# Loads reordered, ffn weight folded beside k of block 1, gate product kept for two blocks, last block refilled

## The edit

The order of the loads becomes: two tiles of x, then Wq with the other two tiles of x between, Wk, the small lora tensors, the ffn weight, Wv, the masks. The stream takes Wq for blocks 0 and 1 and Wk for block 0 only; k of block 1 is done in units, with the lora products and the folds of the ffn weight between them. Ffn of block 0 precedes v of block 0, and ffn of block 1 is done during the attention of block 0. The gate product of the ffn (G) gets a second buffer. Block 6 has no ffn among its units; the last block does ffn of block 6, the output sums of block 6 and its own ffn. The last "y" is made in two halves, the last output units sum in the order of k outside, and their residual sums move from GpSimd to VectorE. ScalarE does one silu on a column at the start. The other lines of the diff adapt semaphores and bank numbers.

```diff
-    at = {i: [] for i in range(-1, 20)}
+    n = len(fill)
+    at = {i: [] for i in range(-1, n)}
     after_o = max(fill.index(("O", b - 1, 3)), 7)
-    after_f = fill.index(("F", b, 3))
+    after_f = fill.index(("F", b, 3)) if ("F", b, 3) in fill else 0
...
-    at[4] += [("qh", h)]
     at[5] += [("no", g)]
+    if t < NTILE:
+        at[3] += [("xst", t)]
+        at[5] += [("xn", t), ("xst", t + 1)]
+        at[6] += [("xn", t + 1)]
     at[after_o] += [("nt", g), ("s", h, 0)]
     at[after_o + 1] += [("s", h, 1), ("kt", h), ("y", g)]
     at[after_o + 2] += [("qkv", h), ("sv", h), ("kvm", h), ("ost", h), ("kvd", h + 1)]
     if t < NTILE:
-        at[5] += [("xst", t)]
-        at[6] += [("xn", t), ("xst", t + 1)]
-        at[8] += [("xn", t + 1)]
         at[max(after_f + 1, 9)] += [("xt", t)]
         at[max(after_f + 2, 12)] += [("xt", t + 1)]
-    last = max(after_o + 5, 13)
+    last = min(max(after_o + 5, 13), n - 3)
     at[last] += [("no", h), ("qh", g + 2)]
-    at[last + 1] += [("nt", h)]
-    at[last + 3] += [("y", h)]
+    at[last + 1] += [("nt", h), ("qh", h + 2)]
+    at[min(last + 3, n - 1)] += [("y", h)]
...
-          ("xst", 5), ("F", 0, 1), ("xn", 5), ("F", 0, 2), ("F", 0, 3), ("xt", 4), ("xt", 5)]
+    s = [("xst", 0), ("xst", 1), ("xn", 0), ("xt", 0), ("xn", 1), ("xt", 1)]
+
+    s += [("st", WQ, 0, 0), ("st", WQ, 1, 0), ("xst", 2), ("xn", 2), ("xt", 2), ("st", WQ, 2, 0),
+          ("xst", 3), ("st", WQ, 3, 0), ("xn", 3), ("xt", 3), ("st", WQ, 4, 0), ("st", WQ, 0, 1),
+          ("st", WQ, 1, 1), ("st", WQ, 5, 0), ("st", WQ, 2, 1), ("st", WQ, 3, 1), ("st", WQ, 6, 0),
+          ("st", WQ, 4, 1), ("st", WQ, 5, 1), ("st", WQ, 7, 0), ("st", WQ, 6, 1), ("st", WQ, 7, 1)]
+    s += [("st", WK, k, 0) for k in range(8)]
+
+    s += [("small",), ("K", 1, 0), ("lp", 0), ("lp", 1), ("K", 1, 1), ("lm", 0), ("lm", 1),
+          ("wf", 0, 0), ("wf", 0, 1), ("K", 1, 2), ("wf", 1, 0), ("wf", 1, 1), ("wf", 2, 0),
+          ("wf", 2, 1), ("K", 1, 3), ("t1", 0)]
+    for k in range(3, 8):
+        s += [("wf", k, 0), ("wf", k, 1)]
+    s += [("cast", WV, k) for k in range(8)]
+    s += four("F", 0) + [("qh", 0), ("kvd", 0), ("qh", 1)] + four("V", 0)
+
+    s += [("s", 0, 0), ("V", 1, 0), ("s", 0, 1), ("kt", 0), ("V", 1, 1), ("gd", 0, 0), ("qkv", 0),
+          ("sv", 0), ("kvm", 0), ("ost", 0), ("kvd", 1), ("V", 1, 2), ("gd", 0, 1), ("s", 1, 0),
+          ("V", 1, 3), ("s", 1, 1), ("kt", 1), ("F", 1, 0), ("no", 0), ("xst", 4), ("F", 1, 1),
+          ("nt", 0), ("qkv", 1), ("sv", 1), ("kvm", 1), ("ost", 1), ("kvd", 2), ("qh", 2), ("F", 1, 2),
+          ("xn", 4), ("xst", 5), ("xt", 4), ("y", 0), ("xn", 5), ("F", 1, 3), ("xt", 5), ("no", 1),
+          ("qh", 3)]
     s += [("cast", WO, k) for k in range(8)]
...
-    s += block_steps(1, four("Q", 2) + four("K", 2) + four("O", 0) + four("F", 1) + four("V", 2))
-    for b in range(2, NB - 1):
+    s += block_steps(1, four("Q", 2) + four("K", 2) + four("O", 0) + four("V", 2))
+    for b in range(2, NB - 2):
         s += block_steps(b, four("O", b - 1) + four("F", b) + four("Q", b + 1) + four("K", b + 1)
                          + four("V", b + 1))
+    b = NB - 2
+    s += block_steps(b, four("O", b - 1) + four("Q", b + 1) + four("K", b + 1) + four("V", b + 1))
...
+    s += [("t1", b), ("s", g, 0), ("F", b - 1, 0), ("s", g, 1), ("kt", g), ("F", b - 1, 1),
+          ("gd", b, 0), ("qkv", g), ("sv", g), ("kvm", g), ("ost", g), ("F", b - 1, 2), ("gd", b, 1),
+          ("s", h, 0), ("F", b - 1, 3), ("s", h, 1), ("O", b - 1, 0), ("no", g), ("O", b - 1, 1),
+          ("qkv", h), ("sv", h), ("ost", h), ("O", b - 1, 2), ("nt", g), ("O", b - 1, 3), ("F", b, 0),
+          ("y", g), ("no", h), ("F", b, 1), ("F", b, 2), ("nt", h), ("F", b, 3), ("OL", 0, 0),
+          ("OL", 0, 1), ("y", h), ("OL", 1, 0), ("OL", 1, 1)]
...
-    G = mk("G", [128, 2048], BF16)
+    G = [mk(f"G{i}", [128, 2048], BF16) for i in range(2)]
...
-    LOADS = [("x", t) for t in range(4)]
-    LOADS += [("w", w, k) for w in (WQ, WK, WV, WF) for k in range(8)]
+    LOADS = [("x", 0), ("x", 1), ("w", WQ, 0), ("w", WQ, 1), ("x", 2), ("w", WQ, 2), ("x", 3)]
+    LOADS += [("w", WQ, k) for k in range(3, 8)]
+    LOADS += [("w", w, k) for w in (WK, WF, WV) for k in range(8)]
...
-            if e == ("w", WV, 7):
+            if e == ("w", WK, 7):
                 for dst, src in ((WG1L, dwg1), (WG2L, dwg2), (COLS, dcol), (DAUXL, ddaux),
                                  (UAUXL, duaux), (LUPL, dlup), (LDL, dldown)):
                     sp.dma_start(out=dst[:], in_=src).then_inc(s_c, 16)
+            if e == ("w", WV, 7):
                 for dst, src in ((MASKT, dmaskt), (LAMQB, dlamqb), (LAMKB, dlamkb), (LAMCB, dlamcb)):
                     sp.dma_start(out=dst[:], in_=src).then_inc(s_m, 16)
...
-                sp.wait_ge(s_res, 4 * b + 2 * c + u + 1)
+                if c == 0:
+                    sp.wait_ge(s_res, 4 * b + u + 1)
+                else:
+                    sp.wait_ge(s_fin, u + 1)
...
+                for i in range(2 if g == NCH - 1 else 1):
+                    n = 4 if g == NCH - 1 else 8
+                    if i == 1:
+                        dve.wait_ge(s_un, g + 2)
+                    dve.scalar_tensor_tensor(
+                        out=A(YT, 0, i * 1024 + c * 128, [[256, n], [1, 128]]),
+                        in0=A(TH, 0, i * 1024 + c * 128, [[256, n], [1, 128]]), scalar=1.0,
+                        in1=A(UN, 0, i * 512, [[128, n], [1, 128]]),
+                        op0=ALU.add, op1=ALU.mult).then_inc(s_y, 1)
...
                                   op=ALU.mult).then_inc(s_ud, 1)
+                if c == 1:
+                    dve.wait_ge(*EMPTIED[st])
+                    dve.wait_ge(*loaded(("r", NB - 1, u)))
+                    acc = A(slot(("r", NB - 1, u)), 0, c * 128, [[256, 4], [1, 128]])
+                    dve.tensor_tensor(out=acc, in0=acc,
+                                      in1=A(SG[n % 2], 0, 0, [[128, 4], [1, 128]]),
+                                      op=ALU.add).then_inc(s_fin, 1)
 
     def act_program(act):
+        act.wait_ge(s_id, 16)
+        act.activation(out=WARM[:], in_=IDB[:, 0:1], func=AF.Silu)
...
-                if b >= 1:
-                    act.wait_ge(*EMPTIED[("O", b - 1, u)])
+                if b >= 2:
+                    act.wait_ge(*EMPTIED[("O", b - 2, u)])
...
+                    if g == NCH - 1 and f == 3:
+                        ins.then_inc(s_un, 1)
...
-                pe.wait_ge(s_y, 2 * (NB - 1) + c + 1)
-                for j in range(4):
-                    oc = 4 * u + j
-                    for k in range(8):
+                for k in range(8):
+                    if k % 4 == 0:
+                        pe.wait_ge(s_y, 2 * (NB - 1) + c + 1 + c * (k // 4))
+                    for j in range(4):
+                        oc = 4 * u + j
...
-            elif kind == "OL":
+            elif kind == "OL" and st[1] == 0:
```

More of the change, by code:

```diff
@@ L218, in build @@
     IDB = mk("IDB", [128, 128], BF16)
+    WARM = mk("WARM", [128, 1], BF16)
     T1 = mk("T1", [128, 256], BF16)
@@ L242, in build @@
     LPB = mk("LPB", [4, 1024], BF16, at=off["YT"] + 2048)
-    UAUXB = mk("UAUXB", [50, 1024], BF16, at=off["G"])
-    LMB = mk("LMB", [50, 1024], BF16, at=off["G"] + 2048)
+    UAUXB = mk("UAUXB", [50, 1024], BF16, at=off["G0"])
+    LMB = mk("LMB", [50, 1024], BF16, at=off["G0"] + 2048)
     PR = [nc.alloc_psum_tensor(f"pr{i}", [128, 512], F32) for i in range(4)]
@@ L294, in build @@
     s_res = sem("residual_added")
+    s_fin = sem("last_residual_added")
     STEPS = make_steps()
-    LOADS = [("x", t) for t in range(4)]
-    LOADS += [("w", w, k) for w in (WQ, WK, WV, WF) for k in range(8)]
+    LOADS = [("x", 0), ("x", 1), ("w", WQ, 0), ("w", WQ, 1), ("x", 2), ("w", WQ, 2), ("x", 3)]
+    LOADS += [("w", WQ, k) for k in range(3, 8)]
+    LOADS += [("w", w, k) for w in (WK, WF, WV) for k in range(8)]
     LOADS += [("x", 4), ("x", 5)]
@@ L323, in build @@
     OTHER = {"xt": s_xte, "kt": s_ktm, "nt": s_un, "kvm": s_kv}
+    STREAM = {}
+    for st in STEPS:
+        if st[0] == "st" and st[2] == 7:
+            STREAM[st] = [("st", "QK"[st[1]], st[3], u) for u in range(4)]
     SUM, EMPTIED = {}, {}
[L325 to L337, removed]
+    na, nd, nu = 0, 0, 0
+    for st in STEPS:
+        for u in STREAM.get(st, [st + (0,), st + (1,)] if st[0] == "gd" else [st]):
+            if u[0] in OTHER:
+                EMPTIED[u] = (OTHER[u[0]], u[1] + 1 + (u == ("nt", NCH - 1)))
+            elif u in TURN or st in STREAM:
+                nu += 1
+                SUM[u] = nu
+                if u[0] in ("O", "OL", "wf"):
+                    nd += 1
+                    EMPTIED[u] = (s_ud, nd)
+                else:
+                    na += 1
+                    EMPTIED[u] = (s_ua, na)
     def bank(u):
@@ L349, in bank_free, with stream_bank @@
         n = TURN[u]
```

(42 more changed lines are left out.)

## What the kernel has to compute

```python
xn = layernorm(x)                                    # x: [8, 2048, 1024] f32
q, k, v = silu(xn @ Wq), silu(xn @ Wk), silu(xn @ Wv)     # all 1024 x 1024
# 16 heads of 64, chunks of 128 tokens, kv carried from chunk to chunk
scores = (qi @ ki.T) * mask
o  = scores @ vi + lam_q * (qi @ kv)
kv = lam_c * kv + (ki * lam_k).T @ vi
o = layernorm(o) * gamma + beta
s = (o * sigmoid(xn @ Wg1 @ Wg2)) @ Wo
w = W + up_aux @ (lora_up @ (lora_down @ down_aux))
x + s * silu(xn @ w + b)
```

## Baseline

| | before |
|---|---|
| time, median of 3 runs | 417.98 us |
| the profiled execution's own time | 419.44 us |
| its span, slowest core | 417.8 us |
| spans of all cores | 411.5 to 417.8 us |
| TensorE matmul busy | 368.0 us (88%) |
| VectorE / ScalarE / GpSimd busy | 167.2 / 182.1 / 162.3 us |
| DMA, whole span | 49.18 MB, mean 118 GB/s |

### Profiler output for the unedited kernel

How to read it: one execution, slowest core, us unless ns; L and a number is a source line. 1 busy time by engine, 2 the same in 40 slices (tenths; PEclk the granted TensorE clock), 3 DMA queues, 4 the chain that set the end, 5 groups by cost and what they waited for, 6 DMA issues and landing times.

```text
span 417.8 us, 10444 instructions; the slowest of 8 cores (411.5 to 417.8 us)
## 1 busy us (share of the span) xinstructions
PE 368.0 (88%) x3900; PEld 283.8 (68%) x3900; DVE 167.2 (40%) x239; ACT 182.1 (44%) x365; POOL 162.3 (39%) x188
## 2 busy tenths in 40 slices
PE   0399957867999999899998999899989999999874
PEld 0278823336778768785887768785878578867764
DVE  3600002597246436531646144702744153514631
ACT  0313322423562472656164724564274715463360
POOL 1666635416655305440352117140554035211633
PEclk9999996977999999999999999999999999999998
DMA  7999997256851621610143003310230001000202
GB/s 189 322 318 327 317 321 243 102 155 202 251 204 53 170 83 54 202 53 0 52 136 121 0 2 142 115 51 2 76 126 3 0 33 72 3 0 2 102 25 80
DMA packets 15985, 49.18 MB, mean 118 GB/s; under 512 B 1962, under 2 KB 4138, under 8 KB 15936
## 3 DMA queue, kind: packets, MB, share of 16 engines
q1 hardware_dynamic: 15936, 48.51, 35.7%
HBM read 40.11 MB, written 8.39 MB: 116 GB/s over the span
## 4 chain that ended last, share of the span: by engine, by line
PE 59%; DMA 11%; DVE 10%; issue 8%; POOL 5%; ACT 5%; SPq 1%; DVEq 1%; ACTq 0%; POOLq 0%
PE pr L718 32%; PE pr L728 11%; PE pr L609 4%; DMA LDL<-ldownt 4%; DMA RING<-wk 3%; PE po L785 2%; DMA RING<-x 2%; PE pr L740 2%; PE ps L757 2%; POOL QH L862 2%; ACT ON L589 2%; DMA RING<-wq 2%; DVE BSX L423 2%; PE pr L682 1%; DVE SAB L473 1%
## 5 line engine op out<-in xcount | busy, mean ns | idle before, releaser
L881 POOL TENSOR_TENSOR RING<-RING,SG 128x512 f32<-128x512 f32 x28 | 35.8, 1280 | 105.6 <-DVE SG L508 103.3
L718 PE MATMUL pr<-XNT,WF 128*128 128x256 bf16 x512 | 59.3, 277 | 2.7 <-DVE WF L463 2.7
L473 DVE TENSOR_TENSOR SAB<-ps,MASKT 128x1024 bf16<-128x1024 f32 x32 | 39.1, 1223 | 55.8 <-PE ps L757 55.6
L718 PEld LDWEIGHTS pr<-XNT,WF 128*128 128x128 bf16 x512 | 50.1, 99 | 10.7 <-issue 4.2
L718 PE MATMUL pr<-YT,WO 128*128 128x256 bf16 x448 | 53.2, 273 | 0.3 <-DVE YT L496 0.3
L600 ACT ACTIVATE UN<-pr,HALF 128x128 bf16<-128x128 bf16 x128 | 46.4, 474 | 12.6 <-PE pr L609 12.6
L728 PE MATMUL pr<-WV,XNT 128*128 128x512 bf16 x224 | 50.6, 381 | 0.2 <-ACT TH L555 0.2
L718 PEld LDWEIGHTS pr<-YT,WO 128*128 128x128 bf16 x448 | 42.1, 98 | 7.2 <-issue 1.7
L496 DVE SCALAR_TENSOR_TENSOR YT<-TH,UN 128x1024 bf16<-128x1024 f32 x16 | 19.5, 1221 | 67.4 <-ACT UN L600 67.4
L718 PE MATMUL pr<-XNT,WQ 128*128 128x256 bf16 x384 | 45.1, 273 | 0.8 <-ACT XNT L527 0.8
L718 PE MATMUL pr<-XNT,WK 128*128 128x256 bf16 x384 | 44.5, 273 | 0.0
(11 more groups left out here) (92 smaller groups left out, 497.1 us busy)
## 6 DMA issues: line engine op xcount, KB each, us to landing
RING<-x SPq DMA_DIRECT2D x16, 512.0 KB, 6.9
RING<-xt SPq DMA_DIRECT2D x16, 512.0 KB, 4.4
y<-RING SPq DMA_DIRECT2D x14, 512.0 KB, 3.1
RING<-wq SPq DMA_DIRECT2D x8, 512.0 KB, 12.5
RING<-wk SPq DMA_DIRECT2D x8, 512.0 KB, 11.3
RING<-wv SPq DMA_DIRECT2D x8, 512.0 KB, 11.8
RING<-wt SPq DMA_DIRECT2D x8, 512.0 KB, 15.7
RING<-wo SPq DMA_DIRECT2D x8, 512.0 KB, 4.5
```

What stands on the lines that cost most here:

```text
L473: dve.tensor_tensor(out=SAB[:, w * 1024:(w + 1) * 1024], in0=PS[:], in1=MASKT[:, w * 1024:(w + 1) * 1024], op=ALU.mult).then_inc(s_mk, 1)
L718: mm = pe.matmul(bank(st)[:, j * 256:(j + 1) * 256], WS[w][:, k * 1024 + oc * 128:k * 1024 + (oc + 1) * 128], src[:, k * 256:(k + 1) * 256 ...
L881: pool.tensor_tensor(out=acc, in0=acc, in1=SG[n % 2][:], op=ALU.add).then_inc(s_res, 1)
```

## Timing with the edit

The changed kernel is slower. Its four runs have a median of 436.46 us (427.9 to 444.73) against 418.23 us for the kernel before.

What follows compares the result with a forecast made beforehand. The prediction took the kernel, where the change acts first, as bound by its loads and what stands in order behind them. Its terms summed as 418 - 5 - 4 - 1 + 2 = 410 us, between 403 and 415.5 us.

Steps and rivals of the forecast that it cites:

- the start of block 1: Until block 1 starts: about the time of before, with ffn of block 1 (7.11 us) done in addition; a gain of 5 us.
- the low clock: Before block 1: idle gaps at a low clock may cost 2 us of what is won there.
- The scores of block 0: Load stage: Wv lands behind the folds, so V and the scores begin near 80 us instead of 68.
- The small tensors land earlier: Load stage: small lora tensors land near 47 us, are cast near 51 us; TensorE still waits some 6 us.
- Block 1 lost: Block 1: only one unit left between its last normalisation and its transposes, 2 us lost.
- The tail: End of the kernel: YT wait covered, last matmuls faster, last sum on VectorE; together 4 us gained.
- the fuller last block: Last block: being fuller, it gives 1 us more.
- The wait for YT: Tail: 2.2 us of waiting for YT is covered by the last ffn unit and the halved product.
- The last 64 matmuls: Tail: their 5.30 us should come near the 3.59 us of the 64 before, since the clock need not fall.
- the last sum on VectorE: Tail: the last sum, done on VectorE, gives 0.6 us.
- The strongest opposite case: Load stage: folds wait for small tensors, Wv for folds, each 6 us later; scores near 92 us, time about 421 us.
- the chance of 0.06 for slower: Whole kernel: slower 0.06, against 0.91 for faster by over 0.3% and 0.03 for within 0.3%.

## Afterwards

### Why the prediction was wrong

Forecast were 410 us, a gain of 8 us; measured was a loss of about 10.5 us.

The main cause of the slowdown is a wait that the prediction doesn't name. The change does ffn of block 1 within the attention of block 0, and there it leaves the normalisation of x tile 5 behind the statistics, the kv decay and the decay of the queries of the second chunk in GpSimd's order. TensorE has one ffn unit left to cover that and then stands for 6.7 us. With the normalisations of x tiles 4 and 5 alone moved ahead of the second chunk, the kernel took 417.77 us against 417.55 us before (ratio 1.0007, 0.9978 to 1.0035), and the stretch from the first scores to block 1 fell from 30.5 to 21.6 us. That is 8.9 of the 10.5 us by the stage, and all of it by the time.

Point by point. Numbers are those of the median core where nothing else is said:

- The prediction put the start of block 1 at about the time of before, with one matrix of 7.0 us more done by then and 2 us lost to the low clock: a gain of 5 us. Block 1 began at 114.6 us instead of 102.6, so the loss was 114.6 - 102.6 - 7.0 = 5.0 us. This step failed, and it failed because it counted TensorE's work and the loads, and not the order of the steps on GpSimd and VectorE in the stretch that was rewritten. With the two normalisations moved, block 1 began at 105.2 us: 105.2 - 102.6 - 7.0 = -4.4 us, a gain near the 5 us forecast. Part of that nearness is luck. The scores of block 0 began near 84 us there and not at 80, and the forecast left 26 to 28 us from them to block 1 (105.9 us before on the slowest core, and up to 2 more), where it took 21.6; the two errors cancel.
- The small tensors land earlier: right, and better than forecast (44.3 us, not 47; a wait of 3.5 us, not 6). But the forecast moved the scores of block 0 on the slowest core from 68 to 80 us, and they began at 88.7. The low clock was taken as 2 us in all; on that core it stayed at 0.50 from 48 to 64 us, a k unit took 3.5 us instead of 1.8, and ffn of block 0 started 7.5 us later than on the best core. With the k units put into the wait instead, the scores began at 81.6 us at the latest, and at 80.0 us on the median core instead of 84.1. This term had the right mechanism and the wrong size.
- Block 1 lost 5.5 us, not 2. The reason given was that one unit stands between its last normalisation (of o) and the transposes; but one stood there before as well. What the change took away are the three units between the statistics and that normalisation, so TensorE now waits 3.7 us for it, and for YT, the product of gate and o, behind it. On the slowest core this is 2.6 us more idle time in the block, and 2.8 us more are busy time at a clock of 0.93 instead of 1.00, at the block's start behind the wait of 6.7 us (0.50 from 120 to 122 us) and at its end behind that of 3.7 (0.60 from 160 to 164 us). Bringing its output units forward won up to 1.9 us on some cores, and led to a wait of 5.7 us for the output weight Wo once block 1 started early; two ffn units back in the block gave 1.3 us there and cost 3.1 us in the block ahead. So the loss is real and its place is known, but no run removed it.
- The tail and the fuller last block: forecast 5 us, measured 2.0. (The three terms of the tail, 2.2, 1.7 and 0.6 us, add up to 4.5, which was put as 4.) The wait for YT was not covered: it is 2.3 us in two pieces, where 2.2 was. The last 64 matmuls were to come near 3.59 us; on the slowest core the last 48 of them alone took 4.48 us at the low clock. Of the three, the last sum on VectorE came as forecast: 0.69 us, where GpSimd took 1.26.

The strongest opposite case named was small tensors and Wv each 6 us later. It did not occur: the small tensors came early. The kernel got slower by another road, so the chance of 0.06 for slower was too low for a schedule in which every engine's order was rewritten.

The Trainium skill, "TensorE: Matmul & The Clock Gate", section "HAM oscillation — how this bites in real kernels", describes waits for loads that drop TensorE's clock so that the work behind them starts cold. The traces here agree: the granted clock was 0.50 from 48 to 64 us behind a wait of 3.5 us on one core. They also show a core that kept 0.97 behind a wait of 3.3 us.

### What to carry to other kernels

When units of matmul work are moved, go through the stretch once for each other engine: for every small operation that TensorE will need, list what stands ahead of it in its own engine's order, and compare that sum with the matmul work left to cover it. Count those units between a chain's links as well as at its end: shortening block 1 took its filler from between the statistics and the normalisation. Filler work is not free where it is taken from; two units moved between neighbouring stretches only moved the wait. After a reordering, expect the next late input (here Wo) to be waiting behind the wait that was removed, and put work into a load wait ahead of the products that depend on it, since the clock behind the wait may cost more than the wait: here an estimated 3 of 4.1 us on the median core.

### What the runs showed of the hardware

VectorE and GpSimd stopped each other, in whole operations. These are three pairs on the slowest core after the change, shortly before block 1. VectorE's YT (the product of gate and o) started at 110.70 us under a GpSimd operation that ended at 111.57, and ended at 112.65: from that end on it took 1.08 us, where its median is 1.22. GpSimd's QH (the queries times their decay) started at 111.53 and ended at 114.63, 1.98 us after YT's end, where its median is 2.12. VectorE's XN (the normalised tile) started at 115.82 under a QH that ended at 117.73, and ended 0.55 us after it, where its median is 0.81. The two GpSimd operations that had started first kept their usual 1.15 and 2.12 us. Each seems to have waited for the other's end with all but its first part. The Trainium skill, "SBUF — State Buffer", section "Who interferes with whom", calls the port pair that the two engines share an exclusive lock, held for a whole instruction. The three pairs agree with that, and none with an even split of the time.

The same program on eight cores left the load stage at times 7.7 us apart (scores 0 from 81.0 to 88.7 us), roughly in the order of the granted clock from 48 to 64 us, 0.97 down to 0.50. Waits of 3.3 and of 3.5 us before the same units were followed by different clocks, and the longest wait, 4.1 us, by 0.69, so the length of the wait alone does not order them. The slowest core, which sets the time, is the one with the lowest clock.
